# Matmuls of zeros on TensorE in three places ahead of a cross network's first tile, and a later load of one weight piece

### What is the reference?

```
e = stack([tbl_f[ids[:, f]] for f in range(39)], axis=1)       # (1024, 39, 16)
x0 = xk = e
for idx in range(3):                                            # w_idx: (39, fields of xk, 128)
    xk = einsum('bid,bjd,ijs->bsd', x0, xk, w_idx) + b_idx
    outs.append(xk)
z = concat(outs[1:], axis=1).sum(-1)                            # (1024, 256)
h = relu(concat([z, dense_ctx], 1) @ W_top1 + b_top1)           # 272 -> 512
h = relu(h @ W_top2 + b_top2)                                   # 512 -> 256
return h @ W_top3
```

### What does the change do?

`keep_warm(n, bank)` issues n matmuls of 128x512 bf16 on the tile `warm`, whose result nobody reads. The tile now holds zeros instead of ones. 18 such matmuls run ahead of the first move, 4 behind the first turn of x0, and 6 ahead of the second move. w1's third piece (chunks 4 and 5) is loaded once group 1's gathers have landed, not group 0's, and the splits of pieces 3 to 5 stand at later places in ScalarE's and VectorE's programs. The first layer's matmuls of group 3 stand one chunk sooner.

```diff
-WARM, WARM_PAIRS, WARM_END = 0, (0, 0, 0, 0), (1, 1)
+WARM_X1, WARM_MOVE = 4, 6
+WARM, WARM_PAIRS, WARM_END = 18, (0, 0, 0, 0), (1, 1)
...
-FIRST_LAYER_SLOTS = (None, None, (0, 2, 3), (-8, 2, 4), (5, 3, 4), (0, 3, 6), (0, 3, 6))
+FIRST_LAYER_SLOTS = (None, None, (0, 2, 3), (-8, 2, 3), (5, 3, 4), (0, 3, 6), (0, 3, 6))
...
             sp.wait_ge(s_emb[0], 16 * GATHER_C[0])
-            for c in range(1, 3):
-                load_w1(sp, c)
+            load_w1(sp, 1)
             sp.wait_ge(s_emb[1], 16 * GATHER_C[1])
-            for c in range(3, CHUNKS // 2):
+            for c in range(2, CHUNKS // 2):
                 load_w1(sp, c)
...
             w1_high(2)
             w1_high(3)
-            w1_high(4)
-            w1_high(5)
...
-                    if at in (2, 4):
-                        w1_high(4 + at)
-                        w1_high(5 + at)
+                    if at in (2, 4, 5):
+                        w1_high({2: 4, 4: 6, 5: 8}[at])
+                        w1_high({2: 5, 4: 7, 5: 9}[at])
...
             turn_x0(0)
+            keep_warm(WARM_X1, p_ps[:, :])
             for tile in range(TILES):
                 for c in range(CHUNKS):
                     at = CHUNKS * tile + c
                     chunk(tile, c)
                     if at == 2:
+                        keep_warm(WARM_MOVE, p_ps[:, :])
                         move(1, (None, 0, 1))
...
-            dve.memset(warm[:, :], 1.0).then_inc(s_warm, 1)
+            dve.memset(warm[:, :], 0.0).then_inc(s_warm, 1)
...
             w1_low(2)
             w1_low(3)
-            w1_low(4)
-            w1_low(5)
             blocks_out(1)
...
-                    if 2 <= at <= 5:
-                        w1_low(4 + at)
+                    for r in {2: (4,), 3: (5,), 4: (6, 7), 5: (8,), 6: (9,)}.get(at, ()):
+                        w1_low(r)
```

### Where does the old version spend its time?

How to read it: one execution, slowest core, us unless ns; L and a number is a source line. 1 busy time by engine, 2 the same in 40 slices (tenths; PEclk the granted TensorE clock), 3 DMA queues, 4 the chain that set the end, 5 groups by cost and what they waited for, 6 DMA issues and landing times.

```text
span 190.4 us, 2931 instructions; the slowest of 8 cores (186.7 to 190.4 us)
## 1 busy us (share of the span) xinstructions
PE 172.7 (91%) x808; PEld 138.6 (73%) x808; DVE 142.6 (75%) x410; ACT 126.4 (66%) x428; POOL 127.9 (67%) x135
## 2 busy tenths in 40 slices
PE   0075999999999799999979999999999999989995
PEld 0075788887777587777757777887777887868994
DVE  1225797987999788998769986999986987894001
ACT  0133776889677599756868776979767999872012
POOL 1784664788889898868784889999585919680000
PEclk9999699999999999999999999999999999999999
DMA  5581614137101499821550001700000000000000
GB/s 95 152 289 42 207 19 116 26 53 225 40 7 28 105 256 341 295 91 28 103 203 5 2 3 29 279 24 0 0 0 0 5 0 0 2 0 3 0 0 0
DMA packets 7419, 14.63 MB, mean 77 GB/s; under 512 B 2722, under 2 KB 5194, under 8 KB 7276
## 3 DMA queue, kind: packets, MB, share of 16 engines
q1 hardware_dynamic: 5866, 13.98, 24.6%
q0 software_dynamic: 1408, 0.34, 1.9%
q10 hardware_dynamic: 130, 0.14, 0.3%
HBM read 13.93 MB, written 0.52 MB: 76 GB/s over the span
## 4 chain that ended last, share of the span: by engine, by line
PE 55%; POOL 23%; DMA 11%; issue 6%; DVE 3%; SPq 1%; POOLq 0%; ACT 0%; DVEq 0%; ACTq 0%
POOL act_part L377 13%; PE t_ps L595 11%; PE t_ps L596 10%; PE t_ps L597 10%; POOL emb L367 8%; PE x_ps L607 8%; PE sh_ps L680 5%; DMA x_shift<-x_dram 4%; DMA w_raw<-w0ab 4%; PE p_ps L632 2%; PE t_ps L666 2%; DMA x_dram<-emb 2%; DVE dve_part L836 2%; DMA emb<-table,idx 1%; POOL x_t L402 1%
## 5 line engine op out<-in xcount | busy, mean ns | idle before, releaser
L494 ACT ACTIVATE act_part<-t_ps,x_t 128x128 f32<-128x128 f32 x320 | 91.9, 377 | 30.6 <-PE t_ps L597 26.3
L836 DVE SCALAR_TENSOR_TENSOR dve_part<-t_ps,x_t,dve_part 128x128 f32<-128x128 f32 x272 | 76.6, 342 | 10.2 <-PE t_ps L597 9.6
L595 PE MATMUL t_ps<-w_hi,x_hi 128*128 128x512 f32 (+1 forms) x160 | 75.5, 472 | 4.4 <-DVE x_lo L792 3.2
L377 POOL TENSOR_TENSOR act_part<-act_part 128x256 f32<-128x256 f32 (+1 forms) x67 | 65.7, 980 | 18.7 <-DVE act_part L847 5.8
L596 PE MATMUL t_ps<-w_lo,x_hi 128*128 128x512 f32 (+1 forms) x160 | 63.0, 394 | 0.0
L597 PE MATMUL t_ps<-w_hi,x_lo 128*128 128x512 f32 (+1 forms) x160 | 62.9, 393 | 0.0
L367 POOL DMA_INDIRECT emb<-table,idx x44 | 47.9, 1089 | 20.6 <-issue 10.3
L595 PEld LDWEIGHTS t_ps<-w_hi,x_hi 128*128 128x128 f32 x160 | 30.4, 190 | 14.7 <-DVE x_lo L792 2.1
L596 PEld LDWEIGHTS t_ps<-w_lo,x_hi 128*128 128x128 f32 x160 | 30.6, 191 | 9.0
L597 PEld LDWEIGHTS t_ps<-w_hi,x_lo 128*128 128x128 f32 x160 | 30.5, 191 | 6.6
L607 PE MATMUL x_ps<-pair,w_sum 117*128 117x384 f32 (+2 forms) x98 | 30.9, 420 | 0.0
(11 more groups left out here) (68 smaller groups left out, 114.2 us busy)
## 6 DMA issues: line engine op xcount, KB each, us to landing
x_shift<-x_dram SPq DMA_DIRECT2D x4, 877.5 KB
w_sb<-L_rec_w SPq DMA_DIRECT2D x1, 2496.0 KB
p_sb<-L_rec_w SPq DMA_DIRECT2D x4, 512.0 KB
x_shift<-x_dram SPq DMA_DIRECT2D x4, 351.0 KB
wt_sb<-W_top SPq DMA_DIRECT2D x2, 512.0 KB
w_raw<-w0ab SPq DMA_DIRECT2D x1, 819.0 KB
emb<-table,idx POOLq DMA_INDIRECT x44
x_rep<-x_dram SPq DMA_DIRECT2D x4, 175.5 KB
```

Source lines behind the costliest of these rows:

```text
L377: pool.tensor_tensor(u[:, to:to + count, :], u[:, to:to + count, :], u[:, of:of + count, :], ALU.add).then_inc(s_sum, 1)
L494: ins = act.activation(act_part[:, tile % 2, PER * ACT_CHUNKS.index(c) + w, :], t_ps[:, (CHUNKS * tile + c) % BANKS, w * MAPS:(w + 1) * MAPS],
L595: pe.matmul(dst, hi, w1_hi[:, cols], start=True, stop=False)
L836: dve.scalar_tensor_tensor(out=acc, in0=src, scalar=x0, in1=other, op0=ALU.mult, op1=ALU.add).then_inc(s_acc, 1)
```

### How long did it take before?

| | us |
|---|---|
| time, median of 3 runs (lowest, highest) | 191.87 (191.44, 192.48) |
| the profiled execution's own time | 192.64 |
| its span on the slowest core (core 3) | 190.4 |
| spans of the eight cores | 186.7 to 190.4 |
| busy on core 3: TensorE | 172.7 (91%) |
| VectorE | 142.6 (75%) |
| GpSimd | 127.9 (67%) |
| ScalarE | 126.4 (66%) |
| mean granted TensorE clock, cores 1 and 3 / the other six | 0.991 / 1.000 |

### What happened to the run time?

Run time went up by 0.72%.

The changed kernel takes 193.09 us (median; 191.62 to 194.93), the kernel before, measured alongside, 191.77 us (190.41 to 193.58). The ratio is 1.0072, 95% interval 1.0049 to 1.0095: 0.7% slower, where 189.9 us and a gain of 1% had been forecast. Ratios, and unless all executions are named the means and spreads of core spans too, leave out executions in which one die ran longer at a lower clock or which lay over 1.5% above the kernel's fastest: two of 22 here, and two of six and four of twelve in the two experiments with 30 matmuls in front.

The account below looks back on a forecast made before the run. TensorE was taken to bound the kernel once started, so its start and clock count; of 3 us and 1.8 us saved early, some 1.9 us survives on core 3: 191.87 - 2.0 = 189.9 us, range 188.5 to 191.5 us.

Parts of the forecast that it names:

- the first move takes about 1.9 us: Start of kernel, core 3: 18 matmuls in the empty stretch before 10.53 us cut the move from 3.74 to about 1.9 us.
- the way to the other side: Clock falls again before the first move, old idle stays, chunks 4 and 5 held back 1.5 us: 193.4 us; slower 0.07.
- the sum: Whole kernel: some 1.9 us left on core 3, everything behind shifting alike, so 191.87 - 2.0 = 189.9 us.
- The start of chunk 0 at 15.4 us, 3 us sooner: Core 3: after the quicker move, VectorE's four products (1.6 us) and two w1_low (1.28 us) set chunk 0's start.
- The late third piece of w1: Before chunk 4: issued only after group 1's gathers (core 3: about 18.4 us), landing near 22.5 us, leaving some 1.9 us gain.
- the start of chunk 4: Core 3: landing near 22.5 us plus 0.6 us w1_high and 0.7 us w1_low gives about 23.8 us, before 25.73 us.
- fall into a wait: Ahead of the second move: the six matmuls (1.3 us) were to run while it waits anyway.

### Why was the prediction wrong?

**The main cause of the loss is the 18 matmuls of zeros ahead of the first rows.** Without them the otherwise changed kernel took 1.0009 of before (0.9977 to 1.0040), with them 1.0072 (1.0049 to 1.0095). With the third piece of w1 loaded at its old place the pair is 0.9994 and 1.0059. Put alone into the kernel before, on one chip with it, they gave 1.0038 (1.0013 to 1.0062). The kernels without them ran in another series of runs than those with them, for the second pair on another chip, each against the kernel before on its own chip; that the chip has no part in the difference is assumed.

**How they cost is shown in part.** Put in alone, they left the mean core where it was (188.1 us in both) and drove the cores apart: the standard deviation of the core spans went from 0.98 to 1.46 us, and the slowest core from 189.6 to 190.3 us on the mean. The time is that of the slowest core. The clock has a part in it: over all 22 executions of the changed kernel a core whose mean granted clock was 1.000 had a span of 186.8 us on the mean, one at 0.991 188.4 us and one at 0.982 189.6 us, and in 21 of them the slowest core was one whose clock had fallen. Two things are left open. With 30 such matmuls in front and the third piece at its old place the clock hardly fell (mean loss of a core 0.2%), and yet the spread was 1.44 us and the ratio 1.0032 (0.9999 to 1.0065). And of the changed kernel's loss of 1.3 us only 0.8 us stands in the slowest span (190.4 us on the mean, against 189.6 us for the kernel before on the first of the three chips): in 5 of the 20 executions that the ratio counts, the time lay 3.3 to 3.9 us above the slowest span, in the other 15 2.2 to 2.5 us, and in 64 executions of the kernel before 2.2 to 2.3 us. What adds that is not known.

**The step that failed: that with 18 matmuls in the empty stretch the first move takes about 1.9 us.** The matmuls ended at 6.6 to 8.1 us and the move began at 9.6 to 11.7 us. Behind these 2.1 to 5.1 us without work the granted clock fell on seven of eight cores of the profile, at 10.0 to 10.8 us: on two ahead of the move, on two at its start, on three 0.1 to 0.8 us into it. On the slowest it was 0.50, the 1.2 GHz level, from 10.8 to 17.6 us, and the move took 3.73 us as before; on the other six of the seven it took 3.0 to 3.7 us. Only on one core, which had idled for 2.4 us, did it take 1.98 us. The Trainium skill, "TensorE: Matmul & The Clock Gate", "HAM oscillation — how this bites in real kernels", warns that a wait between bursts throttles the clock again; the trace agrees on seven of the eight cores. That the clock falls again ahead of the move was named in the forecast as the way to the other side, with 193.4 us, and slower was given 7%: the chance was wrong, since even at the slow pace of 0.43 us each the 18 matmuls take 7.7 us, and the gap that this leaves ahead of first rows at 10.5 us was left out of the sum. That 193.4 us lies near the measured 193.09 us is in part luck, for that way had the late third piece and the six matmuls make up the loss, and with the piece at its old place the loss was still 0.59%.

**The start of chunk 0 at 15.4 us, 3 us sooner,** came out only where the clock held: 14.56 us on one core, 16.2 to 19.2 us on the others, and 16.61 us on the core that the forecast was made for. The mean gain was 0.6 us (17.70 to 17.07 us).

**The late third piece of w1** was rightly named as what eats part of the gain, but the start of chunk 4 was put too early: 23.8 us was forecast for the core that had been slowest, and 24.76 us was measured there (23.8 to 26.5 us over all cores). The term that was too small is the load: on that core the piece was issued at 17.07 us, sooner than assumed, and let ScalarE go on only at 23.32 us, 6.25 us later, where the forecast had it landed at 22.5 us, 4.1 us after its issue. On another core it let ScalarE go on only at 23.79 us, after 2.34 us of waiting; chunk 4 started at 25.19 us, and the clock fell behind that gap to 0.50 from 26 to 28 us. Alone in the kernel before, the late piece cost 0.67% (0.32 to 1.02%). On top of the rest it added 0.13% with the 18 matmuls and 0.15% without them, which is inside the intervals. Why it costs more alone is not settled; these three figures come from different chips.

**The six matmuls ahead of the second move "fall into a wait".** Only in part: from chunk 0 to the second move the kernel before took 3.2 us on most cores, the changed one 3.5 us, and without the six 2.6 us where no other wait stood. The wait they were to fall into is largely gone by the change itself. In the kernel before the second move waits 0.84 to 0.86 us on six cores, on five of them for ScalarE, which selects group 1's rows behind the splits of w1's third piece; with these splits later, and no matmuls of zeros, the stretch took 2.6 us too. So the six cost 0.9 us of their 1.3 us against that, and 0.3 us against the kernel before, and group 3's earlier first layer, which the sum left out, gives 0.28 us back. The 4 and 6 later matmuls with that earlier first layer, but without the 18 and the late piece, gave 0.9994: no effect.

**The sum was made for one core.** The forecast took the slowest core of one profile, found 1.9 us on it and wrote 2.0 us off against the time. That core had been slow because its clock had fallen and because of a wait for x_shift in the middle, which made one tile 1.4 us longer, and it did gain (190.4 to 187.7 us); another took its place at 191.6 us. What should have been asked is which core is slowest in the next execution. On the chip where the 18 matmuls were tried alone it is nearly always one of the same two: cores 5 and 7 were the slowest in 20 of 25 executions of the kernel before, and the 18 matmuls made these two 0.7 us slower, more than any other.

### What carries over to other kernels?

Matmuls that only keep TensorE busy made no kernel faster here, neither with a gap behind them nor when 30 of them reached nearly up to the first rows. The first rows came 2 us apart on different cores, a fixed number of such matmuls left the clock up on one core and down on others, and the slowest core decides. So compare the spread of the core spans and the granted clock of every core over many executions, not the busy time of one core; and when a load is moved back to make room for an earlier start, put its landing against the new time of its consumer.

### What did the runs show that was not expected?

- The records of the clock show its falls but not the slow start. In the kernel before, six cores show 1.000 throughout, yet the first move took 3.7 us on every core, as in the changed kernel at a recorded 0.50, against 1.98 us where the clock was up. VectorE's first-layer products came 0.85 us apart on core 0 (11.62, 12.47, 13.32 us), which is two matmuls of 0.43 us, the 1.2 GHz pace. So a step in the mean clock counts falls after TensorE's first work. The Trainium skill, "TensorE: Matmul & The Clock Gate", "Seeing it yourself", calls the clock's trace events unreliable on trn2; the trace agrees in this stretch.
- Filling more of the gap did not help: with 30 matmuls in front, alone, the kernel took 1.0099 (1.0071 to 1.0127, four executions). x1 of group 0 came 3.6 to 3.8 us after the first move on cores 0 to 3, but 5.6 to 7.3 us on cores 4 to 7; on core 5 a product of VectorE stood still for 2.39 us behind a move that is recorded as done. Cores 5 and 7, already the slowest of that chip, came 1.6 and 1.8 us later on the mean. What holds these cores stays open. Part of it is there without any matmuls of zeros: with the late piece alone, on another chip, cores 4 to 7 took 6.5 to 7.4 us there and cores 0 to 3 5.3 to 6.1 us.
- Which cores lag belongs to the chip: in the kernel before, cores 5 and 7 were the slowest on two chips (188.6 to 189.2 us on the mean), cores 1 and 3 on a third (188.7 and 188.8 us).
